# Two MLPs of a four-layer image block: packed contractions, 128-token tiles, and the layer norms fed into them chunk by chunk

### What is the reference?

```python
# layer 2, after its Fourier block
x_perm = x.transpose(0, 2, 3, 1)
xn2 = _layernorm(x_perm, n2_g, n2_b)
h = jax.nn.gelu(xn2 @ mlp1_w.T + mlp1_b, approximate=False) @ mlp2_w.T + mlp2_b
out = (h + x_perm).transpose(0, 3, 1, 2)
# layer 3: norm, 4x4 windows times the sedenion weights, gelu, projection, then
hbr = layer_norm(x.transpose(0, 2, 3, 1), norm2_g, norm2_b)
hbr = jax.nn.gelu(hbr @ fc1_w + fc1_b, approximate=False)
hbr = hbr @ fc2_w + fc2_b
x = x + hbr.transpose(0, 3, 1, 2)
```

### What does the change do?

The two norms ahead of the MLPs become a stream beside them (`norm_to_channels`), which norms, transposes and splits one chunk of 4 slices at a time, in three buffers. The channels lie as 128 rows and 64 rows; the 64 low rows are put below the 64 high ones, so that the up product of a hidden block takes 5 passes (four of 128 contracted rows, one of 64). The transposes put a chunk's four slices in the order of three tiles of 128 tokens, so that the down product of a chunk has 3 tiles of 18 passes with 128 tokens each; the sum then takes two instructions for each tile. The bias is added to the residual by GpSimd chunk by chunk. The up weights and the norm's scales are loaded in the packed order.

```diff
-             m1=[96, 2, FF], m1b=[128, NF], m2=[128, NF, C], rows=[96, 5, C], lnv=[96, 6, 2], f1=[96, 2, FF], f1b=[128, NF],
...
+             m1=[128, 2, FF], m1b=[128, NF], m2=[128, NF, C], rows=[96, 5, C], lnv=[96, 6, 2], lnw=[128, 4, 2], f1=[128, 2, FF], f1b=[128, NF],
...
+UPS = N2G, N2B, L3N2G, L3N2B
...
-                for kc in range(2):
-                    last = nc.tensor.matmul(bank[:, at + m:at + m + 1], k.t[w][:, kc, m * 128:m * 128 + 128],
-                                            k.t["lnv"][:, b, kc:kc + 1], start=kc == 0, stop=kc == 1)
+                for kc, rows in enumerate((slice(0, 128), slice(0, 64))):
+                    last = nc.tensor.matmul(bank[:, at + m:at + m + 1], k.t[w][rows, kc, m * 128:m * 128 + 128],
+                                            k.t["lnw"][rows, UPS.index(b), kc:kc + 1], start=kc == 0, stop=kc == 1)
...
+NCH = WH // 4
+CHANNELS = slice(0, 128), slice(128, C)
+ROWS = slice(0, 128), slice(0, 64)
+def up_at(j, m):
+    return (max(0, j - .5) + m / 12) / (NCH + .5)
+def down_at(j, i):
+    return (j + 1 + i / 6) / (NCH + .5)
+def norm_to_channels(k, ready, src, dst, parts, bias):
+    nc, rows = k.nc, k.t["rows"]
+    root, rinv, norm, merge, biased, tr, copied, lowered = k.sems(8)
+    high, low = parts
+    before = dict(ready)
+    ready["biased"], ready["channels"], ready["low_channels"] = biased, copied, lowered
+    def bank(j, a):
+        return k.P[ROWS[a], 2 * (j % 2) + a, 0:Q]
+    def tensor(pe):
+        for j in range(NCH):
+            yield down_at(j - 2, 0) if j > 1 else up_at(0, 2 * j)
+            if j >= 2:
+                pe.wait_ge(copied, 2 * (j - 1))
+                pe.wait_ge(lowered, 2 * (j - 1))
+            pe.wait_ge(norm, 4 * j + 4)
+            for a in range(2):
+                tiles = bank(j, a).rearrange("p (i t) -> p i t", t=128)
+                for i in range(4):
+                    to = tiles[:, i, 0:96] if i < 3 else tiles[:, :, 96:128]
+                    last = nc.tensor.transpose(to, dst[:, j % 3, i, CHANNELS[a]], k.t["ident"][0:96, 0:96])
+                last.then_inc(tr, 1)
+    def scalar(act):
+        yield 0
+        k.tables(EXP_LN)
+        act.wait_ge(merge, 6)
+        nc.scalar.activation(k.rs[:], k.rs[:], ACT.Ln, bias=k.eps[0:96, :], scale=1.0 / C).then_inc(root, 1)
+        act.wait_ge(root, 1)
+        nc.scalar.activation(k.rs[:], k.rs[:], ACT.Exp, scale=-.5).then_inc(rinv, 1)
+        k.tables(GELU)
+        for j in range(NCH):
+            yield down_at(j - 2, .5) if j > 1 else up_at(0, 2 * j)
+            for a in range(2):
+                act.wait_ge(tr, 2 * j + a + 1)
+                nc.scalar.activation(high[ROWS[a], a, j, :], bank(j, a), ACT.Copy).then_inc(copied, 1)
+    def vector(dve):
+        yield 0
+        after(dve, before, "statistics")
+        merge_statistics(k, dve, merge)
+        dve.wait_ge(rinv, 1)
+        def lows(j):
+            for a, to in enumerate((low[:, j, :], high[64:128, 1, j, :])):
+                dve.wait_ge(copied, 2 * j + a + 1)
+                nc.vector.tensor_tensor(to, bank(j, a), high[ROWS[a], a, j, :].bitcast(F32), ALU.subtract).then_inc(lowered, 1)
+        for j in range(NCH):
+            yield .01 * j if j < 3 else down_at(j - 3, 0)
+            if j >= 3:
+                dve.wait_ge(tr, 2 * (j - 2))
+            for w in range(4 * j, 4 * j + 4):
+                nc.vector.tensor_scalar(dst[:, j % 3, w % 4, :], src[:, w, :], k.mv[:, 0, w:w + 1], k.rs[:, w:w + 1],
+                                        ALU.subtract, ALU.mult).then_inc(norm, 1)
+            if j in (0, 1):
+                yield .005 + .01 * j
+                lows(j)
+            elif j >= 3:
+                yield down_at(j - 3, 1)
+                lows(j - 1)
+        yield down_at(j - 2, 1)
+        lows(j)
+    def gpsimd(pool):
+        for j in range(NCH):
+            yield down_at(j, 0) - .02
+            pool.wait_ge(norm, 4 * j + 4)
+            part = src[:, 4 * j:4 * j + 4, :]
+            nc.gpsimd.tensor_tensor(part, part, rows[:, bias, :].unsqueeze(1).to_broadcast([96, 4, C]), ALU.add).then_inc(biased, 1)
+    return dict(tensor=tensor, scalar=scalar, vector=vector, gpsimd=gpsimd)
...
-        return k.P[0:96, DOWN + n % 2 if n < WH - 2 else UP + n % 2, 0:C]
+        return k.P[:, DOWN + n % 2 if n < tiles - 2 else UP + n % 2, 0:C]
     def tensor(pe):
         def first(j):
-            tokens = slice(4 * j, 4 * j + 4)
+            all_rows, rest = slice(0, 128), slice(0, 64)
             for m in range(NF):
-                yield max(0, j - 1 + m / 12) / END
+                yield up_at(j, m)
                 n = j * NF + m
                 if n == 0:
                     after(pe, before, "split_weights")
                 if n >= 2:
                     pe.wait_ge(act_done, n - 1)
-                for i, (pw, px) in enumerate(PARTS):
-                    for kc in range(2):
-                        last = nc.tensor.matmul(k.P[:, UP + n % 2, 0:Q], w1[pw][:, kc, m * 128:m * 128 + 128],
-                                                src[px][:, kc, tokens, :].rearrange("p w n -> p (w n)"),
-                                                start=i + kc == 0, stop=i + kc == len(PARTS))
+                terms = [(0, 0, all_rows, src[0][:, 0, j, :]), (0, 0, all_rows, src[1][:, j, :]),
+                         (1, 0, all_rows, src[0][:, 0, j, :]), (0, 1, all_rows, src[0][:, 1, j, :]),
+                         (1, 1, rest, src[0][rest, 1, j, :])]
+                for i, (pw, kc, of, x) in enumerate(terms):
+                    last = nc.tensor.matmul(k.P[:, UP + n % 2, 0:Q], w1[pw][of, kc, m * 128:m * 128 + 128], x,
+                                            start=i == 0, stop=i == len(terms) - 1)
                 last.then_inc(up, 1)
         def second(j):
-            for w in range(4):
-                yield (j + .5 + w / 8) / END
+            for i in range(3):
+                yield down_at(j, i)
                 pe.wait_ge(low, NF * (j + 1))
-                n = 4 * j + w
-                if n == 0:
-                    after(pe, before, "low_channels")
-                if 2 <= n < WH - 2:
-                    pe.wait_ge(added, n - 1)
+                n = 3 * j + i
+                if 2 <= n < tiles - 2:
+                    pe.wait_ge(added, 2 * (n - 1))
                 for m in range(NF):
-                    for i, (ph, pw) in enumerate(PARTS):
-                        last = nc.tensor.matmul(down_bank(n), hid[ph][:, j % 2, m, w * 96:w * 96 + 96],
-                                                w2[pw][:, m, :], start=m + i == 0, stop=m == NF - 1 and i == len(PARTS) - 1)
+                    for p, (ph, pw) in enumerate(PARTS):
+                        last = nc.tensor.matmul(down_bank(n), hid[ph][:, j % 2, m, 128 * i:128 * i + 128],
+                                                w2[pw][:, m, :], start=m + p == 0, stop=m == NF - 1 and p == len(PARTS) - 1)
                 last.then_inc(down, 1)
...
-                act.wait_ge(down, 4 * (j - 1))
+                act.wait_ge(down, 3 * (j - 1))
...
-            for n in range(4 * j, 4 * j + 4):
-                yield (j + .5 + (n % 4 + 1) / 8) / END
-                if n == 0:
-                    after(dve, before, "biased")
+            last = 4 * j + 3
+            for i in range(3):
+                n = 3 * j + i
+                yield down_at(j, i + 1)
+                if i == 0:
+                    dve.wait_ge(biased, j + 1)
                 dve.wait_ge(down, n + 1)
-                nc.vector.tensor_tensor(k.xT[:, n, :], down_bank(n), k.xT[:, n, :], ALU.add).then_inc(added, 1)
-                if store is None and n >= 1:
-                    dve.wait_ge(added, n)
-                    slice_statistics(k, k.xT, n - 1, stat)
+                for part, to in ((slice(0, 96), k.xT[:, 4 * j + i, :]), (slice(96, 128), k.xT[32 * i:32 * i + 32, last, :])):
+                    nc.vector.tensor_tensor(to, down_bank(n)[part, :], to, ALU.add).then_inc(added, 1)
+                if store is None:
+                    dve.wait_ge(added, 2 * n + 1)
+                    slice_statistics(k, k.xT, 4 * j + i, stat)
+            if store is None:
+                dve.wait_ge(added, 6 * (j + 1))
+                slice_statistics(k, k.xT, last, stat)
...
-UNITS = ("load_sedenion", "masked", "rows", "spectral", "rows_inv", "norm_2", "mlp",
-         "norm_3", "sedenion", "split", "norm_4", "mlp_out")
-CUTS = (0, 7, 10, 12)
+UNITS = ("load_sedenion", "masked", "rows", "spectral", "rows_inv", "mlp",
+         "norm_3", "sedenion", "split", "mlp_out")
+CUTS = (0, 6, 9, 10)
...
-        norm_2=lambda: layer_norm(k, ready, k.xT, k.xn, transposed=k.channels[0], low=k.channels[1], add_bias=M2B),
-        mlp=lambda: k.beside(split_mlp(k, ready, k.channels, k.hidden, k.f1, "m1b", k.f2), sedenion_weights(k, ready)),
+        mlp=lambda: k.beside(norm_to_channels(k, ready, k.xT, k.ring, k.channels, M2B),
```

(73 more changed lines are left out.)

### What does the profiler show before the change?

The page is one execution under the profiler, slowest core; times in us unless marked ns, Lnnn a source line. Parts: engine busy times, 40 slices in busy tenths (PEclk is TensorE's granted clock), DMA queues, the critical chain, the costliest instruction groups (busy, mean ns, idle before and its releaser), DMA issues. The chain is left out here.

```text
span 1114.5 us, 12344 instructions; the slowest of 8 cores (1101.8 to 1114.5 us)
## 1 busy us (share of the span) xinstructions
PE 922.4 (83%) x4458; PEld 631.2 (57%) x4458; DVE 825.5 (74%) x1194; ACT 512.7 (46%) x1032; POOL 494.6 (44%) x283
## 2 busy tenths in 40 slices
PE   5376798998998998767768699974998599995998
PEld 2142354454454554434336444453998599994998
DVE  4499899899899999999579267759398847139432
ACT  3436566556656566565433266612642201132552
POOL 0366878887887988888210000013677300003000
PEclk9588799899899899998966699975998699997999
DMA  6413233233222222252040502110000000000001
GB/s 156 112 58 89 66 86 97 63 96 84 73 95 72 85 85 85 59 149 57 6 89 1 128 1 48 44 38 1 1 1 1 1 1 1 1 1 0 12 22 33
DMA packets 25038, 58.43 MB, mean 52 GB/s; under 512 B 4019, under 2 KB 10656, under 8 KB 24592
## 3 DMA queue, kind: packets, MB, share of 16 engines
q1 hardware_dynamic: 24978, 57.65, 19.1%
HBM read 52.04 MB, written 5.60 MB: 52 GB/s over the span
## 5 line engine op out<-in xcount | busy, mean ns | idle before, releaser
L859 POOL TENSOR_TENSOR arena<-delta_u,b_and_c 128x768 f32<-128x768 f32 x144 | 273.6, 1927 | 44.9 <-DMA b_and_c<-bc_scratch 43.9
L969 DVE TENSOR_TENSOR_SCAN arena<-psum,state,arena 128x384 f32<-128x384 f32 x288 | 271.3, 993 | 25.8 <-ACT psum L874 14.5
L921 PE MATMUL psum<-arena,ident 128*128 128x384 f32 x576 | 220.6, 527 | 25.6 <-DVE arena L891 21.4
L874 ACT ACTIVATE psum<-delta,A 128x384 f32<-128x384 f32 x288 | 164.1, 574 | 90.5 <-DVE arena L969 90.0
L921 PEld LDWEIGHTS psum<-arena,ident 128*128 128x128 f32 x576 | 116.8, 206 | 120.0 <-DVE arena L891 29.2
L891 POOL TENSOR_TENSOR arena<-arena,b_and_c 128x768 f32<-128x768 f32 x48 | 91.5, 1906 | 90.2 <-DVE arena L891 63.2
L891 DVE TENSOR_TENSOR arena<-arena,b_and_c 128x768 f32<-128x768 f32 x96 | 120.8, 1294 | 0.0
L2157 PE MATMUL psum<-arena,minus_weights 96*96 96x144 f32 x752 | 94.8, 290 | 0.6 <-ACT arena L1509 0.6
L2157 PEld LDWEIGHTS psum<-arena,minus_weights 96*96 96x96 f32 x752 | 94.4, 166 | 1.0 <-ACT arena L1509 1.0
L1444 POOL TENSOR_TENSOR arena<-arena,rows 96x1152 f32<-96x1152 f32 x8 | 21.4, 2671 | 163.2 <-DVE arena L1481 163.2
L1559 POOL CAST f_high<-m 128x1152 fp32r<-128x1152 f32 (+1 forms) x2 | 3.0, 1500 | 196.2 <-DVE f1b L441 167.3
(11 more groups left out here) (194 smaller groups left out, 1716.2 us busy)
## 6 DMA issues: line engine op xcount, KB each, us to landing
b_and_c<-bc_scratch SPq DMA_DIRECT2D x48, 768.0 KB, 5.3
transformed_weights<-in_wsed SPq DMA_DIRECT2D x1, 2304.0 KB, 12.8
arena<-in_x SPq DMA_DIRECT2D x1, 1728.0 KB, 14.0
spec_in_scratch<-arena SPq DMA_DIRECT2D x6, 288.0 KB, 3.5
out<-arena SPq DMA_DIRECT2D x6, 288.0 KB, 2.6
x_piece<-in_x SPq DMA_DIRECT2D x5, 324.0 KB, 6.2
arena<-spec_in_scratch SPq DMA_DIRECT2D x2, 612.0 KB, 8.5
m<-in_m SPq DMA_DIRECT2D x2, 576.0 KB
```

What stands on the lines that cost most here:

```text
L859: k.nc.gpsimd.tensor_tensor(self.hw(n), of.du[:, m, :].unsqueeze(1).to_broadcast([128, 2, TT]), k.bc[:, P % BC, 0, :, :], ALU.mult).then_i ...
L874: k.nc.scalar.activation(self.decay_bank(i), of.delta[:, n % ND, :], ACT.Exp, scale=k.A[:, at:at + 1]).then_inc(self.decay, 1)
L921: made = k.nc.tensor.matmul(of.acc[m][:, 0:TT], k.t["ident"][:], self.hw(n)[:, sub, :], start=p == 0 and sub == 0, stop=p == self.PAIRS - ...
L969: nc.vector.tensor_tensor_scan(states, self.decay_bank(i), states, k.state[:, at:at + 1], ALU.mult, ALU.add).then_inc(self.scanned, 1)
```

### How long did it take before?

| what | value |
|---|---|
| median of the runs | 1115.91 us |
| the profiled execution, own time | 1116.32 us |
| its span, slowest core (all: 1101.8 to 1114.5) | 1114.5 us |
| TensorE matmul busy | 922.4 us, 83% |
| TensorE weight load busy | 631.2 us, 57% |
| VectorE busy | 825.5 us, 74% |
| ScalarE busy | 512.7 us, 46% |
| GpSimd busy | 494.6 us, 44% |
| mean granted clock of this core | 0.887 |
| GpSimd's bias sums in each of the two norms | 4 of 2.67 us |
| VectorE busy, first MLP, 802 to 828 us | 20.45 of 26.00 us |
| norm of the first MLP begins, first MLP's last statistics end | 758.4 us, 866.4 us |
| norm of the second MLP begins, its last sum ends | 1012.1 us, 1111.4 us |

### What happened to the run time?

The kernel now needs 2.6% more time.

The changed kernel is slower: the ratio of its time to that of the kernel before is 1.0257, with a 95% interval of 1.0213 to 1.0300. Of its four executions two ran with the cores of one die at a lower granted clock; the other two took 1142.99 and 1143.47 us. The kernel before took 1114.35 us beside it (the median of four). The prediction was 1080 us. The profiled execution took 1142.99 us, with a span of 1141.2 us on the slowest core (1123.6 to 1141.2).

A forecast was written before the change was run, and what follows sets the result against it. TensorE was taken to bound the second MLP (about 21 us gained) and VectorE to end the first (about 16 us): together 37 us, 1116 - 37 = 1079, taken as 1080 us for stalls, range 1065 to 1098 us.

The forecast's parts named there:

- in place of 21: Second MLP, TensorE the bound: up and down savings and an earlier start, less transposes and waits, leave about 21 us.
- VectorE's idle time as the gain of the first MLP: First MLP: about 15 us idle at its start and 5 later, less 12 added sums (4 us), can be won.
- Packing takes 36 of 216 up passes away, 6.3 us: Up products of an MLP: 36 fewer passes at 0.175 us each save 6.3 us.
- its case for a slower kernel: Down passes save nothing, norms and splits wait behind VectorE's transforms, TensorE idles into half clock: about 1124 us; slower by over 0.5%, 0.02.
- If a pass stays near 93 ns, the down products save 8.6 us.: Second MLP's down products: 432 passes fall to 324, still 192 moved columns each; saves 8.6 us at 93 ns a pass.
- its rival, at 117 ns: Down products: a 128-column weight load sets the pitch at 117 ns or more, saving nothing; part of the slower case, 0.02.
- The first up product of the second MLP 13 us sooner: Second MLP: up products begin after one chunk's norm, eight transposes and split, about 13 us sooner.
- Given back: 4 us of transposes, 3 us of waits in the second MLP.: Second MLP: some 40 transposes between the products cost about 4 us, new waits between engines some 3 us.
- The first MLP gains 16 us, VectorE setting the end.: First MLP: about 16 us won, VectorE setting the end; GpSimd's 57.9 us of low parts and some 11 of sums just below.

### Why was the prediction wrong?

The forecast was 1080 us and faster; the kernel took about 1143 us, 2.57% more than before. The main cause of its being slower is one pass in five. The packed up product has four passes that contract 128 rows and one that contracts 64, and going to the 64-row pass and back costs TensorE 0.365 us in each product: 1.24 us in place of 0.875. With the fifth pass widened to 128 rows alone, the kernel took 1115.65 us (ratio to before 1.0006, 0.9987 to 1.0025), 28 us less. The same pass put into the kernel before, which has six passes of 96 rows, made it 4.28% slower, by 0.362 us a product at full clock. With the 64-row passes of neighbouring products placed side by side, as many of them and half the switches, the ratio was 1.0074. With 96 rows the pass cost nothing extra (1112.81 us in one execution).

That is 28 of the 63 us between forecast and measurement. Without the switch the kernel was still 35.65 us above 1080 us, and by stages (means of 8 cores) most of that lies in the first MLP: it took 12.2 us more than before where 16 us less were forecast. The second MLP gained 15.3 us in place of 21, and the first MLP began 4.5 us later. So two steps failed: the price of an up product, and VectorE's idle time as the gain of the first MLP.

Point by point:

- **"Packing takes 36 of 216 up passes away, 6.3 us" in each MLP.** This is the step that made the kernel slower. It priced a product as the number of passes times the pitch of equal passes. The passes did go, and without the 64-row switch a chunk of six products went up in 5.54 us where it had been 6.30, a gain of 4.6 us over six chunks. With the switch it took 7.44 us: 36 products x 0.365 = 13.1 us lost in the second MLP, where TensorE is the bound. There it took 104.8 us with the switch and 84.7 us without it; the other 7 us of this difference go with the clock (next point). The Trainium skill, TensorEngine Tiling (Array Packing), Key Properties, says that "Changing tiling mode (not just tile) drains the TensorE", and under Tiling Modes it lists 128 rows and twice 64 rows as different modes. The traces agree: passes of 128 and 96 rows follow each other at 0.18 us, those of 128 and 64 rows at 0.27 and 0.37 us. The cost could not have been read from the trace of the kernel before, which has no such pair of passes in its MLPs.
- **Half clock.** The prediction had TensorE idle into its half clock only in its case for a slower kernel. In fact TensorE was held at half clock without idling: on the slowest core, second MLP, it was granted 0.50 from 1041 to 1062 us and recorded busy for all 21 us, and the full clock came only after the down products had begun. In two of the eight cores it came earlier, and their second MLP took 98.0 and 97.5 us where four others took 107.7 us, one 102.6 and one 108.9 us, the list being the same; without the switches all eight took 84.3 to 85.2 us. So with an early clock the loss there is the 13 us of the switches, and a late one adds 10. In the first MLP the three cores that had the full clock between 785 and 795 us took 115.2, 116.1 and 119.4 us, where it was 116.8 us without the switch, and the five that were at 0.50 there took 123.5 to 125.6 us: in that MLP the loss goes mostly with the clock. That the switches go with the late clock is shown by these runs; how the chip decides isn't.
- **"If a pass stays near 93 ns, the down products save 8.6 us."** They saved 2.5 us in an MLP: a chunk's down products took 6.04 us in place of 6.46, six times. A pass that loads 128 columns of weights took 112 ns, one that loads 96 took 90 ns, both moving 192 columns. The prediction had this only as its rival, at 117 ns. The Trainium skill, TensorE: Matmul & The Clock Gate, section LDWEIGHTS (loading the stationary operand), gives a weight load as its columns over 1.2, in ns; by this an estimate is 107 ns for 128 columns and 80 ns for 96, and the measured pitches lie 5 to 10 ns above these, and in the up products, which move 384 columns, a load of 128 columns doesn't show (175 ns).
- **The first up product of the second MLP 13 us sooner.** It came 14.5 us sooner, 5.7 us after the norm's start in place of 20.2 us. Right.
- **Given back: 4 us of transposes, 3 us of waits in the second MLP.** About right. Without the switch the second MLP gained 15.3 us: 14.9 us by the earlier first up product of that kernel, 4.6 by the up and 2.5 by the down products, less 3.3 us of transposes (five times 0.66 us), less 3.4 us that are left over for waits. The chain shows waits of this size: the chunks followed each other at 13.2 us where TensorE's own work was 12.24 us.
- **The first MLP gains 16 us, VectorE setting the end.** This is the other step that failed: the engine was right and the size wrong. Even without the switch the first MLP took 12.2 us more than before (116.8 against 104.6 us). The prediction took VectorE's busy time of before as given and let it fill its idle time. But the norms used to run ahead of GpSimd's low parts, 13.9 us for 24 slices; beside them four slices took 6.7 us in place of 1.25, and the 24 took 19.7 us in the changed kernel and 23.6 us in the one without the switch. With the widened pass and most of the norms moved ahead again, the kernel was 0.55% faster than before (ratio 0.9945, 0.9927 to 0.9962) and the first MLP took 111.4 us. With 36 us of VectorE's transform of the sedenion weights left out it took 92.5 us. In the first MLP the chunks thus put more work, and slower work, on the engine that was already the bound. The remaining 7 us (111.4 against 104.6) were not taken apart by a run. In size they fit what VectorE still had to do more: its residual sums took 12.9 us in place of 8.4 (36 in place of 24), as the prediction had priced them, and its norms 17.0 in place of 13.9.
- **The start.** The first MLP began 2.4 us later, and the prediction passed over what lies ahead of it. The products that fold the norms' biases took 11.6 us in place of 7.4 (two groups of 24 passes, 5.36 and 6.23 us, before 2.73 and 4.68), now that they alternate 128 and 64 rows. This fits the switch but wasn't tried alone, and little of it need reach the start: TensorE then waited 0.8 us for a transfer where it had waited 3.3 us. The kernel before with only its sixth pass changed, and so nothing ahead of the first MLP, began it 1.5 us later as well.

The 28 us between the changed kernel and the one with five equal passes are more than the 23 us of the mean core, because the late clock spread the cores: three of them had a first MLP of 123 to 126 us and a second of 107.7 us or more, and those three end last.

### What carries over to other kernels?

A packed contraction that leaves a remainder of 64 rows is better padded to 96 or 128 rows where the extra rows hold something harmless: the pass streams as many columns, and here it was worth 28 us. Judge TensorE by the intervals between the starts of its passes and by the granted clock; its busy time read 100% over the holes. And before work is moved beside another engine's, look at what its instructions cost there: the same norm took five times as long beside GpSimd's sums as ahead of them.

### What did the runs show of the hardware that was not expected?

- A pass of 64 rows between passes of 128 (or 96) rows cost 0.36 us at 2.4 GHz, spread over three intervals (0.27, 0.37 and 0.28 us in place of 0.175 us); two such passes in a row cost it once; a pass of 96 rows cost nothing.
- TensorE recorded busy for 21.00 of 21.00 us was granted 0.50 throughout. The profile's busy time doesn't tell a stream with these holes from one without.
- VectorE's tensor_scalar of 96x192, both sides in SBUF, took 0.31 us alone and 1.67 us beside GpSimd's sums of two SBUF inputs. The Trainium skill, GPSIMD Engine Reference, Specifications, says that GpSimd's SBUF interfaces are shared with VectorE, with contention for VectorE instructions in a 2-port mode or with two SBUF inputs. The trace agrees that the two engines collide, by the 0.31 and 1.67 us; it doesn't show the mode.
- The collision worked both ways: with 36 us of VectorE's transform left out, GpSimd's low parts of 128x384 took 1149 ns in place of 1453 ns each.
